# Attention layer on 8 cores: row maxima of units 1 and 2 over the first key group moved up between the projections, with an earlier table load, split row transfers, filler transposes and a reordered close

## The diff under test

It has five parts.

1. **The plan of maxima.** `EARLY` grows from 4 to 12 tiles: units 0, 1 and 2 over group 0. `SECOND` shrinks from 8 to 6, all of unit 1 over group 1. So 26 tiles stand before the steps, where 20 stood; from step 24 on the plan is the same as before. On PE the early tiles stand between items 3 and 4 of group 2, after `turn_third(3)`, and after the first item of group 3. On DVE `swapped(2)` comes after six of them and `swapped(3)` after two tiles of `SECOND`.
2. **ACT.** The square root of `third_norm(3)` is taken ahead of `middle(1)`, `third_norm(3)` ahead of `queries(2)`, and the table load of the exponent comes after `values(2)` instead of ahead of `turned_third(3)`.
3. **The first row of maxima.** Of its four transfers two stay on ACT and two go to SP, inside group 2's first part.
4. **Filler transposes.** `idle_turns` issues four transposes into an unused bank at three places of the close.
5. **The close.** The token-major products of wo come first, each with a bank and a signal of its own, then those in the other layout.

```diff
-    early = tiles_of(0, 0)
+    early = tiles_of(0, 0) + tiles_of(1, 0) + tiles_of(2, 0)
     first = tiles_of(0, 1)
-    second = tiles_of(1, 0) + tiles_of(1, 1)[:4]
-    late = tiles_of(1, 1)[4:] + [t for u in range(2, UNITS) for j in (0, 1) for t in tiles_of(u, j)] + [
+    second = tiles_of(1, 1)[:6]
+    late = tiles_of(1, 1)[6:] + tiles_of(2, 1) + tiles_of(3, 0) + tiles_of(3, 1) + [
...
+                    if (g, p, blk) == (2, 0, 3):
+
+                        sp.wait_ge(mx_done, MAX_INDEX["rows", 0] + 1)
+                        for h in range(2, HG):
+                            sp.dma_start(qst[KROWS:SROWS, h, 0:QB], m_row[:, 0, h * OT:(h + 1) * OT]).then_inc(m_first, 16)
...
         keys(2)
+        deviation(LN[3, 3])
         middle(1)
+        third_norm(3)
         queries(2)
-        third_norm(3)
-        act.activation(sd[:, CLOSE, 1:2], eps[:, :], ACT.Exp).then_inc(table_ok, 1)
         turned_third(3)
         values(2)
+        act.activation(sd[:, CLOSE, 1:2], eps[:, :], ACT.Exp).then_inc(table_ok, 1)
...
-        for h in range(HG):
+        for h in range(2):
             act.dma_start(qst[KROWS:SROWS, h, 0:QB], m_row[:, 0, h * OT:(h + 1) * OT]).then_inc(m_first, 16)
...
+        for t in range(2):
+            dve.wait_ge(wo_ok, t + 1)
+            dve.tensor_tensor(xo[:, 2 + t, :], ps[:, TB + t, t * D:(t + 1) * D], xo[:, 2 + t, :], ALU.add).then_inc(x3_ok, 1)
+        dve.wait_ge(x3_ok, 2)
+        dve.bn_stats(st[:, CLOSE, 2, :], xo[:, 2, :]).then_inc(stats, 1)
+        dve.wait_ge(wo_ok, 3)
         for t in range(2):
             to = x3T[:, :, QB + t * P:QB + (t + 1) * P]
-            dve.tensor_tensor(to, ps[:, TB, :].rearrange("p (c t) -> p c t", c=KC)[:, :, t * P:(t + 1) * P], to,
+            dve.tensor_tensor(to, ps[:, OV, :].rearrange("p (c t) -> p c t", c=KC)[:, :, t * P:(t + 1) * P], to,
                               ALU.add).then_inc(x3_ok, 1)
-        dve.wait_ge(wo_ok, 2)
-        dve.tensor_tensor(xo[:, 2:4, :], ps[:, TB + 1, :].rearrange("p (t d) -> p t d", t=2), xo[:, 2:4, :], ALU.add).then_inc(x3_ok, 1)
-        dve.wait_ge(x3_ok, 3)
-        statistics(CLOSE, lambda j: xo[:, j, :], range(2, 4), CLOSE * GT + 2)
+        dve.bn_stats(st[:, CLOSE, 3, :], xo[:, 3, :]).then_inc(stats, 1)
+        aggregate(CLOSE, range(2, 4), CLOSE * GT + 2)
...
+        def idle_turns():
+            for _ in range(IDLE_TURNS):
+                pe.transpose(ps[:, 1, 0:P], ident[:, :], ident[:, :])
+
         for s in range(len(STEPS) - PV_LAG, len(STEPS)):
             weigh(s)
+        idle_turns()
         bank_of_maxima(("back", len(BLOCKS) - 1))
+        idle_turns()
...
         transposes(0, 1, lambda j: vals[:, j, :], range(KC - 1, KC)).then_inc(c_tr, 1)
+        idle_turns()
         pe.wait_ge(c_sb, 1)
+        for t in range(2):
+            token_major(2 + t, TB + t, ctxT, wo, range(KC - 1, KC)).then_inc(wo_ok, 1)
```

More of the change, by code:

```diff
@@ L82 @@
 ROOM = 0
+IDLE_TURNS = 4
 CLOSING = {("ctx", 0): -7, ("wo", 0): -4, ("turn", 0): -3, ("ffn", 0): 1, ("ctx", 1): 4, ("wo", 1): 6, ("turn", 1): 8}
@@ L489, in third_norm @@
             e = LN[3, g]
-            deviation(e)
             act.wait_ge(nb_ok, GROUPS + g + 1)
@@ L583, in _ @@
         deviation(LN[2, 2])
+        deviation(LN[3, 0])
         third_norm(0)
@@ L588, in _ @@
         deviation(LN[2, 3])
+        deviation(LN[3, 1])
         third_norm(1)
@@ L598, in _ @@
         queries(1)
+        deviation(LN[3, 2])
         third_norm(2)
@@ L868, in _ @@
         dve.wait_ge(const_ok, CONSTS)
-        for item in EARLY[:2]:
+        for item in EARLY[:6]:
             bank_of_maxima(item)
         swapped(2)
-        for item in EARLY[2:]:
+        for item in EARLY[6:]:
             bank_of_maxima(item)
@@ L877, in _ @@
         bank_of_maxima(("rows", 0))
+        for item in SECOND[:2]:
+            bank_of_maxima(item)
         swapped(3)
-        for item in SECOND:
+        for item in SECOND[2:]:
             bank_of_maxima(item)
@@ L1179, in _ @@
         pe.wait_ge(hide_ok, 1)
[L1180 to L1183, removed]
-        turn_third(3)
+        for item in EARLY[:2]:
+            bank_of_maxima(item)
+        keys_queries_values(2, (3,))
+        for item in EARLY[2:4]:
+            bank_of_maxima(item)
+        turn_third(3)
+        for item in EARLY[4:6]:
+            bank_of_maxima(item)
+        keys_queries_values(2, (4,), EARLY[6:8])
+        for item in EARLY[8:10]:
+            bank_of_maxima(item)
         for n in range(3):
             keys_queries_values(3, (n,))
+            if n == 0:
+                for item in EARLY[10:]:
+                    bank_of_maxima(item)
             for item in FIRST[0:4] if n == 0 else FIRST[2 + 2 * n:4 + 2 * n]:
                 bank_of_maxima(item)
-        keys_queries_values(3, (3,), [("rows", 0)])
-        for item in SECOND[:3]:
+        keys_queries_values(3, (3,), [("rows", 0)] + SECOND[:2])
+        for item in SECOND[2:4]:
             bank_of_maxima(item)
-        keys_queries_values(3, (4,), SECOND[3:5])
-        for item in SECOND[5:]:
+        keys_queries_values(3, (4,))
+        for item in SECOND[4:]:
             bank_of_maxima(item)
@@ L1220, in _ @@
                 first_tile(FIRST_TILE[s + 1])
+        def idle_turns():
+            for _ in range(IDLE_TURNS):
+                pe.transpose(ps[:, 1, 0:P], ident[:, :], ident[:, :])
         for s in range(len(STEPS) - PV_LAG, len(STEPS)):
             weigh(s)
+        idle_turns()
         bank_of_maxima(("back", len(BLOCKS) - 1))
+        idle_turns()
         pe.wait_ge(mx_done, len(MAX_ORDER))
         transposes(0, 1, lambda j: vals[:, j, :], range(KC - 1, KC)).then_inc(c_tr, 1)
+        idle_turns()
         pe.wait_ge(c_sb, 1)
+        for t in range(2):
+            token_major(2 + t, TB + t, ctxT, wo, range(KC - 1, KC)).then_inc(wo_ok, 1)
         for c in range(KC):
-            last = pe.matmul(ps[:, TB, c * QB:(c + 1) * QB], wo[:, KC - 1, c * P:(c + 1) * P], ctxT[:, KC - 1, QB:],
+            last = pe.matmul(ps[:, OV, c * QB:(c + 1) * QB], wo[:, KC - 1, c * P:(c + 1) * P], ctxT[:, KC - 1, QB:],
                              start=True, stop=True)
         last.then_inc(wo_ok, 1)
-        for j in range(2, 4):
-            last = token_major(j, TB + 1, ctxT, wo, range(KC - 1, KC))
-        last.then_inc(wo_ok, 1)
-        for j in range(2, 4):
-            pe.wait_ge(x3_ok, j - 1)
-            token_major(j, MB + j % 2, x3T, weff).then_inc(ff_ok, 1)
+        for t in range(2):
+            pe.wait_ge(x3_ok, 3 + t)
+            token_major(2 + t, MB + t, x3T, weff).then_inc(ff_ok, 1)
 def tokens_of(c):
```

1 line of the change is left out of this document (removed).

## The program it belongs to

```python
x = x + linear_attention(layernorm(x), W_q, W_k, W_v, W_o)   # 16 heads of 64, no softmax
x = x + ffn(layernorm(x), weight, disha)                     # x @ weight.T + pooled @ disha
x = x + attention_b(layernorm(x), wq, wk, wv, wo, biases)    # 16 heads of 16, rope, causal softmax
x = x + ffn(layernorm(x), weight, disha)                     # x: 2 x 2048 x 256, float32
```

## Baseline

| | before |
|---|---|
| median of 3 runs | 261.36 us |
| the profiled execution | 260.9 us |
| its slowest core, span | 259.0 us (core 3; the eight cores 255.4 to 259.0) |
| PE busy | 233.6 us, 90% of the span |
| DVE busy | 168.2 us, 65% |
| ACT busy | 133.1 us, 51% |
| POOL busy | 79.2 us, 31% |

### One profiled run, no edit

One profiled execution on the slowest core, in us unless ns is written; L12 is line 12 of the kernel. 1 busy time (PEld: TensorE's weight loads), 2 busy tenths in 40 slices (PEclk: granted clock), 3 DMA queues, 4 the chain that ended last, 5 costly groups with the idle time before them and its releaser, 6 DMA issues.

```text
span 259.0 us, 6616 instructions; the slowest of 8 cores (255.4 to 259.0 us)
## 1 busy us (share of the span) xinstructions
PE 233.6 (90%) x2561; PEld 155.9 (60%) x2561; DVE 168.2 (65%) x433; ACT 133.1 (51%) x219; POOL 79.2 (31%) x104
## 2 busy tenths in 40 slices
PE   0899999999899997787899888999999999899865
PEld 0787588888577774444445455665555554676543
DVE  3631331879547996367789999979889887322134
ACT  4485230123663746743427444585676666467820
POOL 4001000000041457948968623362221221112200
PEclk9999999999999999999979999999999999999967
DMA  6999970000000826505504424000000000000011
GB/s 175 275 325 225 288 277 32 12 0 0 4 0 21 232 53 178 127 3 152 155 4 106 128 79 104 5 3 3 1 3 3 3 3 3 1 3 4 1 43 41
DMA packets 21121, 19.89 MB, mean 77 GB/s; under 512 B 8034, under 2 KB 20066, under 8 KB 20962
## 3 DMA queue, kind: packets, MB, share of 16 engines
q1 hardware_dynamic: 21018, 19.45, 27.0%
q10 hardware_dynamic: 72, 0.00, 0.0%
HBM read 10.37 MB, written 0.52 MB: 42 GB/s over the span
## 4 chain that ended last, share of the span: by engine, by line
PE 61%; DVE 22%; ACT 7%; issue 4%; DMA 3%; POOL 1%; SPq 0%; POOLq 0%; DVEq 0%; ACTq 0%
PE ps L940 11%; PE ps L1076 11%; PE ps L1092 10%; DVE pm L774 10%; PE ps L1020 10%; PE ps L1102 3%; PE ps L922 3%; PE ps L1155 3%; DMA x<-in_x 3%; PE ps L1116 3%; DVE region_p L739 2%; PE ps L993 1%; DVE ps L771 1%; ACT xn L495 1%; DVE region_p L751 1%
## 5 line engine op out<-in xcount | busy, mean ns | idle before, releaser
L643 ACT ACTIVATE region_p<-ps 128x1024 f32<-128x1024 f32 (+3 forms) x96 | 69.1, 772 | 46.7 <-PE ps L1076 46.6
L774 DVE TENSOR_REDUCE pm<-ps 128x1 f32<-128x512 f32 (+2 forms) x128 | 76.2, 633 | 14.3 <-PE ps L1020 11.5
L1020 PE MATMUL ps<-region_k,qst 96*32 96x512 bf16 (+3 forms) x640 | 49.7, 357 | 8.0 <-DVE pm L774 5.8
L446 POOL TENSOR_TENSOR region_p<-region_p,seen 128x128 int32<-128x128 int32 x64 | 28.6, 456 | 77.5 <-ACT region_p L643 77.2
L1092 PE MATMUL ps<-region_p,vu 128*17 128x256 f32 (+7 forms) x768 | 39.0, 322 | 0.5 <-ACT region_p L643 0.4
L1076 PE MATMUL ps<-qst,region_k 98*128 98x256 bf16 (+7 forms) x384 | 38.4, 242 | 0.5 <-ACT region_p L643 0.4
L1076 PEld LDWEIGHTS ps<-qst,region_k 98*128 98x128 bf16 x384 | 29.6, 97 | 12.4 <-issue 4.9
L1020 PEld LDWEIGHTS ps<-region_k,qst 96*32 96x32 bf16 x640 | 14.4, 95 | 26.5 <-DVE pm L774 15.6
L1092 PEld LDWEIGHTS ps<-region_p,vu 128*17 128x17 f32 x768 | 20.1, 98 | 16.3 <-issue 1.9
L399 POOL TENSOR_TENSOR region_p<-region_p,region_r 128x1024 f32<-128x1024 f32 x4 | 9.4, 2361 | 40.2 <-ACT region_p L512 40.2
L940 PE MATMUL ps<-wqkvo,region_t 128*128 128x256 f32 x80 | 20.9, 401 | 0.4 <-DVE region_t L799 0.4
(11 more groups left out here) (125 smaller groups left out, 286.5 us busy)
## 6 DMA issues: line engine op xcount, KB each, us to landing
region_k<-hml SPq DMA_DIRECT2D x24, 256.0 KB, 3.2
region_r<-in_rope SPq DMA_DIRECT2D x1, 2048.0 KB, 17.8
x<-in_x SPq DMA_DIRECT2D x3, 512.0 KB, 8.5
qst<-hml SPq DMA_DIRECT2D x24, 64.0 KB, 2.8
region_k<-in_wvT_a SPq DMA_DIRECT2D x1, 1024.0 KB, 13.7
region_k<-in_wkT_a SPq DMA_DIRECT2D x1, 1024.0 KB, 15.7
region_k<-in_woT_a SPq DMA_DIRECT2D x1, 1024.0 KB, 19.1
region_k<-in_wq_a SPq DMA_DIRECT2D x4, 256.0 KB, 11.0
```

Source lines behind the costliest of these rows:

```text
L446: pool.tensor_tensor(tile, tile, seen[:, :].unsqueeze(1).to_broadcast([P, HG, OT]), ALU.mult).then_inc(hid_ok, 1)
L643: act.activation(prob[:, s % SLOTS_P, :, off:], ps[:, bank:bank + 2, :].rearrange("p b (h t) -> p (b h) t", t=QB)[:, :, off:], ACT.Exp, sc ...
L774: dve.tensor_reduce(to, bank[:, 0:keys], AX.X, ALU.max).then_inc(mx_done, 1)
L1020: last = pe.matmul(ps[h * COLS:(h + 1) * COLS, bank, 0:keys], qst[0:KROWS, u * HG + h, (j * GT + a) * OT:(j * GT + a + 1) * OT], kst[0:KRO ...
```

## Measured

Change in run time: -1.4%.

The changed kernel takes 257.78 us (median of 6 runs, 256.83 to 258.65); the kernel before took 261.25 beside it. The ratio is 0.9862, 95% interval 0.9834 to 0.989: 1.4% faster. The forecast was 256.5 us, range 254.0 to 259.3. The profiled execution took 256.83 us, with a longest span of 254.9.

A forecast was written before the change was run, and what follows sets the result against it. Bound by DVE's maxima beside early steps, PE from 180 us. Core without a fall 255.5 - 2.2 - 0.3 = 253.0; slowest + 1.3 = 254.3; + 1.9 around it = 256.2; with part of the median's excess 256.5 us, range 254.0 to 259.3.

The forecast's parts named there:

- The likeliest case: Whole kernel: first scores 1.3 us sooner, steps 2.2, close 0.3, clock mostly kept, giving 256.5 us; chance 0.50.
- the new wait: End of step 16's items: PE idles about 2 us for group 3's transfers, limiting the steps' gain to 2.2 us, not 4.2.
- First scores 1.3 us sooner: Ahead of the steps: first scores at 122.85 instead of 124.13 us on core 3.
- PE gets there at 111.9: Second half of group 3's keys: PE, following DVE through six banks, reaches it at 111.9 us, where it was 111.65.
- DVE's relief of 2.9 us: Steps up to 23: tiles of maxima moved ahead of the steps spare DVE 0.59 + 1.15 + 1.15 = 2.9 us.
- The close, 0.3 us: Token-major wo products first: statistics complete 3.5 us after the products start instead of 3.8, saving 0.3 us.
- The clock in the close: Last block: fillers keep most cores at full clock; half clock there had cost core 3 2.06 us.
- The slowest of eight still loses 1.3 us somewhere: Slowest core, place not given: 1.3 us lost although most cores keep their clock, taking 253.0 to 254.3 us.
- No new wait: Rival at step 16: group 3's parts land in time, steps move by 4.2 us, total 254.5 us; chance 0.12.
- The clock falls as before: Rival: slowest core's clock falls despite fillers, which cost up to 0.9 us; 258.2, up to 259.6 us; chance 0.22.
- The plan does nothing: Rival: DVE's pace between projections eats the 1.3 us start gain; total 257.6 to 258.7 us; chance 0.13.
- Slower: Rival: late group 3 parts stall PE at step 16; 1% slower at a landing of 157 us; chance 0.03.

The follow-up runs named there:

- run 7: Changed kernel with banks of maxima cut between the halves of group 3's key products: 258.32 us, ratio 0.9867 to the kernel before.
- runs 1 and 2: Run 1: kernel before with only the fillers added, 259.93 us, ratio 0.9958. Run 2: changed kernel without fillers, 259.63 us, ratio 0.9935.
- Runs 1 and 3: Run 1: kernel before with only the fillers added, 259.93 us. Run 3: changed kernel with the old plan of maxima, 259.79 us.
- run 3: Changed kernel with the old plan of maxima put back, all other parts of the change kept: 259.79 us, ratio 0.9955 to the kernel before.
- run 4: Kernel before the change with the new plan of maxima alone: 262.46 us, ratio 1.0035 to the kernel before.
- run 6: Changed kernel with each product for the maxima in steps 8 to 11 preceded by the same product over half its keys: 258.89 us, ratio 0.9879.
- run 9: Changed kernel with all four transfers of the first row of maxima issued by ACT again: 258.2 us, ratio 0.9885 to the kernel before.

## Afterwards

### Why the prediction held, and where it did not

- **Median and sign** lie where forecast: 257.78 against 256.5, inside the range. The likeliest case came only in part, with parts of two rivals in it, and the number owes something to luck, as the point on the new wait says.
- **First scores 1.3 us sooner: mis-sized.** 0.5 to 0.6. The stretch behind the row gained 1.5 us as counted (from 6.8 to 5.3 between row and scores). The term that failed stands ahead of it: the first half of the keys 0.45 sooner was 0.2, "PE gets there at 111.9" for the second half, 0.25 later, was 0.92 later, and so the row 0.93 later instead of 0.3. The sum itself was short. The way from the first half to the second was 3.58 us before with four banks; two more at 0.55 us make 4.68, which is what the trace shows, and I wrote 111.9 - 107.6 = 4.3. The two banks cost their full 1.1 us because they stand behind a product during which DVE had nothing to reduce; run 7, which writes them inside the products, gets 0.8 us back at the row. The first half missed by 0.3 for another reason: from 104.14 on PE waited only 0.20 us for DVE, so its own work set the start, and not DVE's pace.
- **The new wait: right in place and cause, too large as the rule for all cores.** I had 2 us on PE and so 2.2 us of gain at the end of the steps. Core 5 has 2.14 us, released by a transfer, and gained 1.5. The other four wait 0.67 to 1.31 and gained 2.3 to 2.8. The last six transfers started 1.5 us sooner and not 1.1. But from the first of them to the last SP took 3.7 us on core 3 and 5.2 on core 5, where my base, core 2 before, had 4.3: I had taken that as fixed. I built the 2.2 us on the landing alone, and on core 3, where DVE never stood idle, the landing sets nothing: its 2.9 us at step 24 come from the first scores and DVE's relief. That the mean gain of the five cores at the end, 2.3, lies so near 2.2 is in part luck. The sentence that nothing in the trace of before waits for these parts was wrong too: on its core 4 PE had waited for one.

```profile
150.38 0.40 PE L1020 MATMUL ps<-region_k,qst 96*32 96x512 bf16 x4 [0.44 <-DMA region_k<-hml]
```

- **DVE's relief of 2.9 us** arrived only in part: core 3 is 0.6 us sooner at the first scores and 2.9 at step 24, so 2.3 came between. The idle times in DVE's timeline from 124 to 162 us sum to 2.1 us there, and to 1.3 on core 2 before: DVE, given less, waits more for PE.
- **The close, 0.3 us: about right.** The statistics are 0.4 us sooner. Runs 1 and 3 differ there by the order of products: 9.5 to 9.8 us against 9.2 to 9.45.
- **The clock in the close: right**, shown by runs 1 and 2. "The slowest of eight still loses 1.3 us somewhere" came true at 140: at the transposes 1.0 to 1.5 us against four of the cores of full clock, and 0.2 against core 5. I had given no place and no reason. The new plan itself thinned PE's work there. In three stretches of 2 us from 38 us behind the product on, PE is busy 1.63, 1.38 and 1.58 us on all eight cores after, within 0.01, and 1.84, 1.86 and 1.56 on core 0 before, of which the rows below show nearly the same stretches. With the old plan none of 24 cores fell between 138 and 150. The thin stretch is not the whole cause: five cores had the same one and kept their clock, and what parts them is open.

```profile
136.00:138.00 2.00, 1.77 (x43) 1.00 (x44) 1.95 (x6) 1.81 (x3) 1.55 (x2) 1.00 0.11 26
138.00:140.00 2.00, 1.93 (x44) 1.09 (x33) 1.97 (x5) 0.87 (x1) 1.93 (x3) 1.00 0.80 200
140.00:142.00 2.00, 1.41 (x21) 0.48 (x18) 2.00 (x5) 1.86 (x4) 1.52 (x1) 1.00 0.65 168
```

- **The missing 1.3 us of the median.** The slowest core's span is 254.9 where 254.3 was forecast. From the query product to its end it took 254.9 - 98.85 = 156.05 us; the forecast, built on core 2 that began at 97.87, was 156.4. The core just began 1.0 us later, a spread I had not counted. The other 0.7 us is between this execution and the median: 0.95 us, where before it was 0.46 and the forecast took 0.3 of it. The 1.44 us that the forecast gives to the earlier fall of core 3 takes in its later start; counted from the product it was 149.36 - 148.14 = 1.2 us.
- **Rivals.** *No new wait* is refuted by core 5; core 3 comes near it in the wait, but gained 2.9 us there and not 4.2. *The clock falls as before* is refuted in the close; a fall at 140, which the kernel before did not have, took its place. *The plan does nothing* is refuted by run 3 (0.9955, with the plan 0.9862), but it is what the plan alone does (run 4). *Slower* did not come: the landing was at 150.5 on core 5.

### What to carry to other kernels

Work moved into idle time of one engine must be fed by the other: when VectorE reduces what TensorE writes, a product of 2 us between two banks starves it, and the moved work waits behind that product. Two edits may be worth nothing apart and 1% together (here the plan, and ScalarE's order with the split row), so take each out of the whole as well as adding it to the kernel before. And where work is taken out from beside a stretch, look at how busy TensorE is left there: the clock fell on a third of the cores at the place that the new plan had thinned.

### What I had not expected

- The clock fell at five places of these kernels (104, 126 to 134, 138 to 150, 150 to 162 us and the close), and at 104 a wait of 1.85 us came before it on the cores that fell and on those that did not. A fall costs 1 us or more, and the slowest of eight cores sets the time, so one core in eight is enough.
- With doubled products at one place, the falls came at the next thin place, 10 us later, on five cores of eight (run 6).
- The same transfer of the same kernel landed in time on the four odd cores and 1.4 us late on the four even ones (run 9).
- Two cores that began the same six transfers at the same point finished issuing them 1.5 us apart, because single issues took 1.65 us instead of 0.6 (cores 5 and 3 after).
